# Expert weights of a second ffn: a ring of four in its loop, or all 32 loaded a stage earlier

## The diff under test

The weights of all 32 experts get their own places on chip. SyncE starts their loads in attention1, four experts in each of the steps k = 0 to 7, and ffn1 loads rows alone. TensorE waits once for all weights, ahead of the first `turn`; its loop over experts is unrolled in Python. SyncE's wait for `dn_full` goes. To make room, four buffers that only ffn0 uses are allocated in that stage, and the buffer `odd` of the final sum lies over part of the gate and up weights.

```diff
@@ -120,11 +120,11 @@
     sp.dma_start(g.ffn1_x[:, r, :, :], xe[bass.ds(e * CAP1, CAP1), :].rearrange("(a p) d -> p a d", p=128)).then_inc(arrived, 16)
 
 
-def load_weights1(sp, g, w, e, r, arrived):
-
-    sp.dma_start(g.ffn1_wgu[:, r, :, :], w["L1_ffn_w_gate_up"][bass.ds(e, 1), :, :].rearrange(
-        "e (c p) i -> p (e c) i", p=128)).then_inc(arrived, 16)
-    sp.dma_start(g.ffn1_wdn[:, r, :], w["L1_ffn_w_down"][bass.ds(e, 1), :, :].rearrange("e i d -> (e i) d")).then_inc(arrived, 16)
+def load_weights1(sp, g, w, e):
+
+    sp.dma_start(g.ffn1_wgu[:, e, :, :], w["L1_ffn_w_gate_up"][e, :, :].rearrange(
+        "(c p) i -> p c i", p=128)).then_inc(g.ffn1_sems[f"w_in{e % RING1}"], 16)
+    sp.dma_start(g.ffn1_wdn[:, e, :], w["L1_ffn_w_down"][e, :, :]).then_inc(g.ffn1_sems[f"w_in{e % RING1}"], 16)
 
 
 def within(b):
@@ -819,6 +819,10 @@
         def ps(name):
             return ctx.enter_context(nc.psum_tensor(name, [128, 512], F32))
 
+        g.wraw = sb("wraw1", [128, 4, DC, D])
+        g.graw = sb("graw", [E1, D])
+        g.wd = sb("wd", [128, DC])
+        g.woT = sb("woT", [128, DC, D])
         h, cst = g.h, g.cst
         ident = cst[:, C_ID:C_ID + 128]
         SLOTS = 8
@@ -1470,8 +1473,6 @@
             sp.dma_start(swd[:, :], w["L1_ffn_shared_w_down"]).then_inc(sw_in, 16)
             for s in g.ffn1_sems.values():
                 sp.sem_clear(s)
-            for e in range(RING1):
-                load_weights1(sp, g, w, e, e, g.ffn1_sems[f"w_in{e}"])
 
             def step(s):
                 k = s.k
@@ -1483,6 +1484,9 @@
                     sp.dma_start(rows_of(out, k - 2, 1),
                                  h[:, bass.ds((k - 2) * (2 * D), 2 * D)].rearrange("p (t d) -> p t d", t=2)).then_inc(
                                      g.ffn1_sems["base_out"], 16)
+                if 0 <= k < 8:
+                    for e in range(4 * k, 4 * k + 4):
+                        load_weights1(sp, g, w, e)
 
             run_steps(sp, step)
             for q in range(HELD_ROWS):
@@ -1894,7 +1898,8 @@
         CHUNKS, HELD = 8, 8
         WIDE = JOINED // 128 // CHUNKS * D
         even = sb("even", [128, HELD, WIDE])
-        odd = sb("odd", [128, HELD, WIDE])
+        assert 2 * DC * 2 * I1 == WIDE
+        odd = wgu[:, 0:2 * HELD, :, :].rearrange("p (a e) c i -> p a (e c i)", a=HELD)
         hit = sb("hit", [128, 2, CT, K])
         part = sb("part", [128, 2, CT, K])
         dump = sb("dump", [128, CT])
@@ -1920,9 +1925,7 @@
                 sp.wait_ge(t_full, e - RING + 1)
                 sp.wait_ge(weighed, e - RING + 1)
                 sp.wait_ge(placed, e - RING + 1)
-                sp.wait_ge(dn_full, e - RING + 1)
                 load_rows1(sp, g, xe, e, r, x_in[r])
-                load_weights1(sp, g, w, e, r, w_in[r])
 
             with sp.Fori(1, E // RING) as i:
                 for r in range(RING):
@@ -1963,12 +1966,11 @@
                 mm.then_inc(t_full, 1)
 
             def up(e, r, i):
-                pe.wait_ge(w_in[r], 32 * i + 32)
                 pe.wait_ge(t_out, e + 1)
                 pe.wait_ge(a_set, e - 1) if not isinstance(e, int) or e > 1 else None
                 for n in range(2):
                     for c in range(DC):
-                        mm = pe.matmul(pgu[r % 2][:, CAP * n:CAP * n + CAP], wgu[:, r, c, I1 * n:I1 * n + I1],
+                        mm = pe.matmul(pgu[r % 2][:, CAP * n:CAP * n + CAP], wgu[:, e, c, I1 * n:I1 * n + I1],
                                        xT[:, r % 2, c, :], start=(c == 0), stop=(c == DC - 1))
                 mm.then_inc(gu_full, 1)
 
@@ -1976,10 +1978,12 @@
                 pe.wait_ge(a_set, e + 1)
                 pe.wait_ge(y_set, e - 1) if not isinstance(e, int) or e > 1 else None
                 for t in range(CT):
-                    mm = pe.matmul(pdn[r % 2][:, D * t:D * t + D], a[:, r % 2, 128 * t:128 * t + 128], wdn[:, r, :],
+                    mm = pe.matmul(pdn[r % 2][:, D * t:D * t + D], a[:, r % 2, 128 * t:128 * t + 128], wdn[:, e, :],
                                    start=True, stop=True)
                 mm.then_inc(dn_full, 1)
 
+            for r in range(RING):
+                pe.wait_ge(w_in[r], 32 * E // RING)
             turn(0, 0, 0)
             turn(1, 1, 0)
             up(0, 0, 0)
@@ -1989,7 +1993,7 @@
             turn(3, 3, 0)
             up(2, 2, 0)
             down(1, 1)
-            with pe.Fori(0, E // RING - 1) as i:
+            for i in range(E // RING - 1):
                 for r in range(RING):
                     e = RING * i + r
                     turn(e + RING, r, i + 1)
@@ -2151,21 +2155,17 @@
         xs = nc.dram_tensor("xs", (E0 * XROWS, XW), F32, kind="Internal").ap()
         ys = nc.dram_tensor("ys", (YROWS, D), F32, kind="Internal").ap()
         stage_attention0(nc, g, x, w, xe, acc, out)
-        g.wraw = sb("wraw1", [128, 4, DC, D])
-        g.graw = sb("graw", [E1, D])
-        g.wd = sb("wd", [128, DC])
         g.nbd = sb("nbd", [HT, 1])
         g.oscale = sb("oscale", [HT, 1])
         g.dcst = sb("dcst", [HT, C_END2])
         g.wqk = sb("wqk", [128, DC, D])
-        g.woT = sb("woT", [128, DC, D])
         g.wvo = sb("wvo", [128, DC, D + 1])
         g.gT = sb("gT", [128, DC, E1])
         g.yg = sb("yg", [HT, 2, 2, D])
         stage_ffn0(nc, g, w, xs, ys, xe, acc, out)
         g.ffn1_x = sb("ffn1_x", [128, RING1, CAP1 // 128, ROW])
-        g.ffn1_wgu = sb("ffn1_wgu", [128, RING1, DC, 2 * I1])
-        g.ffn1_wdn = sb("ffn1_wdn", [I1, RING1, D])
+        g.ffn1_wgu = sb("ffn1_wgu", [128, E1, DC, 2 * I1])
+        g.ffn1_wdn = sb("ffn1_wdn", [I1, E1, D])
         stage_attention1(nc, g, w, ys, xe, out)
         stage_ffn1(nc, g, w, xe, acc, out)
```

More of the change, by code:

```diff
@@ L1383, in stage_attention1 @@
         HELD_ROWS = 4
-        wraw, graw, wd, nbd, oscale, dcst, loaded = (
-            g.wraw, g.graw, g.wd, g.nbd, g.oscale, g.dcst, g.attention1_in)
+        nbd, oscale, dcst = g.nbd, g.oscale, g.dcst
         wqk, wvo, gT, yg = g.wqk, g.wvo, g.gT, g.yg
```

## The program it belongs to

```python
probs = jax.nn.softmax(x @ gate_w.T, axis=-1)            # 4000 tokens, 32 experts
topk_w, topk_idx = jax.lax.top_k(probs, 4)
topk_w = topk_w / jnp.sum(topk_w, axis=-1, keepdims=True)
...                                                      # up to C = 256 rows of each expert into buf
gu = jnp.einsum('ech,ehi->eci', buf[:, :C], w_gate_up)   # 256 -> 2 x 128
expert_out = jnp.einsum('eci,eih->ech', _silu_and_mul(gu), w_down)
...
routed = jnp.zeros_like(x).at[t_s].add(expert_out[e_s, slot] * gate)
shared = _silu_and_mul(x @ shared_w_gate_up) @ shared_w_down
return (routed + shared).reshape(b, s, h)                # and h + this
```

## Where the time went without the edit

| | before |
|---|---|
| median of 3 runs | 1255.39 us (1252.38 to 1256.25) |
| the profiled execution | 1256.97 us, its span 1255.1 us |
| granted TensorE clock, mean | 0.915 |
| busy share of the span: PE, DVE, ACT, POOL | 82%, 63%, 51%, 71% |
| DMA moved | 108.50 MB, mean 86 GB/s |

### Profiler output for the unedited kernel

How to read it: one execution, slowest core, us unless ns; L and a number is a source line. 1 busy time by engine, 2 the same in 40 slices (tenths; PEclk the granted TensorE clock), 3 DMA queues, 4 the chain that set the end, 5 groups by cost and what they waited for, 6 DMA issues and landing times. The chain is left out here.

```text
span 1255.1 us, 25256 instructions
## 1 busy us (share of the span) xinstructions
PE 1027.9 (82%) x6866; PEld 813.5 (65%) x6867; DVE 793.7 (63%) x3430; ACT 637.9 (51%) x1857; POOL 894.2 (71%) x926
## 2 busy tenths in 40 slices
PE   6679999999999999999867599948888885488840
PEld 3457777777777777777656477737776674466630
DVE  4676777777777777777478544437888876143423
ACT  2277777777777777777711133325565553122210
POOL 0788889999988989989437535514787878477870
PEclk9799999999999999999965699969999997699985
DMA  5100111101111112000072333232343211399979
GB/s 177 39 16 18 52 52 52 50 10 40 50 51 50 51 50 90 19 1 2 1 217 71 95 98 107 87 112 60 110 127 96 55 25 21 81 239 236 228 124 396
DMA packets 90589, 108.50 MB, mean 86 GB/s; under 512 B 25680, under 2 KB 76424, under 8 KB 90396
## 3 DMA queue, kind: packets, MB, share of 16 engines
q1 hardware_dynamic: 58380, 81.70, 20.2%
q0 software_dynamic: 31568, 25.51, 10.3%
q10 hardware_dynamic: 576, 0.53, 0.1%
HBM read 59.21 MB, written 57.58 MB: 93 GB/s over the span
## 5 line engine op out<-in xcount | busy, mean ns | idle before, releaser
L532 ACT ACTIVATE pr<-sm,nmax 125x125 f32<-125x125 f32 (+1 forms) x512 | 224.6, 443 | 7.5 <-DVE nmax L678 7.4
L778 POOL TENSOR_TENSOR pr<-pr,rinv 125x250 f32<-125x250 f32 (+1 forms) x256 | 203.1, 815 | 16.8 <-DVE rinv L685 16.8
L766 POOL TENSOR_TENSOR rot<-rot,cst 128x500 f32<-128x500 f32 x128 | 149.3, 1166 | 52.6 <-DVE rot L696 50.7
L1841 POOL DMA_INDIRECT xe<-c_xr,c_rowi x128 | 156.0, 1219 | 40.6 <-issue 37.3
L678 DVE CUSTOM_DVE_ANT_0 sm<-Sp,cst 125x125 f32<-125x125 f32 (+1 forms) x512 | 150.1, 350 | 45.7 <-issue 45.7
L539 ACT COPY prT<-PT 125x750 f32<-125x750 f32 x128 | 100.8, 787 | 127.0 <-PE PT L393 127.0
L393 PEld LDWEIGHTS PT<-cst,pr 125*125 125x125 f32 x768 | 93.9, 189 | 48.9 <-issue 47.8
L393 PE MATMUL PT<-cst,pr 125*125 125x125 f32 x768 | 117.3, 289 | 6.4 <-POOL pr L778 6.2
L384 PE MATMUL Sp<-kT,qT 64*125 64x125 f32 (+1 forms) x1024 | 117.7, 349 | 0.6 <-POOL qT L771 0.3
L422 PE MATMUL Pj<-wo,oT 128*125 128x256 f32 x768 | 101.5, 281 | 1.4 <-DVE oT L663 1.4
L422 PEld LDWEIGHTS Pj<-wo,oT 128*125 128x125 f32 x768 | 97.8, 186 | 5.6 <-DVE oT L663 1.6
(11 more groups left out here) (279 smaller groups left out, 2433.2 us busy)
## 6 DMA issues: line engine op xcount, KB each, us to landing
xe<-wraw SPq DMA_DIRECT2D x16, 530.0 KB, 4.9
ffn_x<-xe SPq DMA_DIRECT2D x32, 265.0 KB, 4.1
ffn_wgu<-in_L_ffn_w_gate_up_dram SPq DMA_DIRECT2D x32, 256.0 KB, 3.7
xin<-in_x_dram SPq DMA_DIRECT2D x16, 500.0 KB, 4.0
b_xg<-xs SPq DMA_DIRECT2D x39, 128.5 KB, 2.1
acc<-wraw SPq DMA_DIRECT2D x9, 512.0 KB, 5.8
b_w<-in_L_ffn_W_dram SPq DMA_DIRECT2D x16, 256.0 KB, 6.2
ffn_wdn<-in_L_ffn_w_down_dram SPq DMA_DIRECT2D x32, 128.0 KB, 4.3
```

The source lines that it names most:

```text
L532: e = act.activation(pr[:, t % 2, hd, c], sm[:, t % 2, hd, c], ACT.Exp, bias=nmax[:, t % 2, it, hd:hd + 1], scale=-1.0, accum_out=sums[:, ...
L766: pool.tensor_tensor(turned, turned, cst[:, C_SIN:C_SIN + N].unsqueeze(1).broadcast_to([128, 2, N]), ALU.mult).then_inc(rot_set, 1)
L778: e = pool.tensor_tensor(part, part, rinv[:, t % 2, :, it:it + 1].broadcast_to([HT, 2, HT * (it + 1)]), ALU.mult)
L1841: pool.indirect_dma_start(xe[:, :], bass.IndirectOffsetOnAxis(ap=rowi[:, q, it, c:c + 1], axis=0), xr[:, q, it, :], None, bounds_check=E * ...
```

## Timing with the edit

Run time went down by 1.1%.

The changed kernel takes 1242.34 us (median of 4 runs, 1236.49 to 1243.70), against 1253.89 us for the kernel before (now the median of 4 runs, 1251.46 to 1256.25). The ratio over all runs is 0.9892, 95% interval 0.9866 to 0.9918: faster by about 1.1% (the two medians alone differ by 11.6 us, 0.9%). The profiled execution took 1242.51 us, its span is 1240.7 us, 14.4 us less than before; that is more than the medians differ by, because the profiled execution of the kernel before lies 3 us above its median.

The account below looks back on a forecast made before the run. It took GpSimd's scatters in ffn1, each waiting until expert e-2's transfer had landed, to set the pace. 1255.4 us less 7 (ffn1's loop) plus 0.5 (attention1) gave about 1249 us, range 1242 to 1258.

Parts of the forecast that it names:

- The loads move to attention1 ... I take off 0.5 us: Attention1, eight of its sixteen steps: the weight loads moved there mostly hide, costing 0.5 us.
- nearly 1: Attention1: the DMA share rises from 0.44 to nearly 1 when 12.6 MB of weight loads move there.
- The strongest rival: Attention1: queued weights delay row fetches and scatters 1.5 us in each of eight steps, 12 us, 1260 us; slower: chance 0.12.
- The mechanism in ffn1's loop: ffn1's loop: without 28 weight loads, a pair of experts goes from 8.17 towards 7.42 us; 7 us gained.
- the floor: ffn1's loop: four indirect DMAs, two small additions and gaps fill GpSimd, so a pair goes no lower than 7.42 us.
- the eleven pairs from 1115.87 us on: ffn1's loop up to 1205.83 us: the pairs counted for the gain, at most about 8.3 us, taken as 7.
- writing out TensorE's loop moves nothing: ffn1's loop over experts on TensorE: unrolling it gains nothing, since TensorE isn't last there.
- The final sum: End of the kernel: the sum of even and odd parts stays as before.

## Looking back

### Why the prediction was right in direction and too small

The forecast was 1249 us: 7 us gained in ffn1's loop and 0.5 us lost in attention1, 6.5 us together. Measured were 1242.34 us against 1253.89 us for the kernel before, a gain of 11.6 us.

**The main cause of the gain has two parts, both of them weight loads that stood in the way.** With ffn1's 28 weight loads left out of the kernel before and nothing else, it took 1245.19 us instead of 1253.77, ratio 0.9935 (0.9907 to 0.9963): 8.6 us. With the other four experts' loads, which were issued ahead of attention1's first row fetch, moved behind it and nothing else, it took 1248.22 us, ratio 0.9956 (0.9936 to 0.9976): 5.5 us. Together that is 14.1 us by the medians and 1.1% by the ratios; the change itself gave 11.6 us by the medians, 1.1% by its ratio, and 10 to 17 us by the interval of that ratio.

**The step that failed: "The loads move to attention1 ... I take off 0.5 us".** It saw only the loads that the change adds to attention1, not the eight issues (1.5 MB) that the same diff takes away at its head. So attention1 was put down as 0.5 us slower where it became 5.5 us faster. At its head SyncE spent 3.9 us on issuing those eight loads, and the fetch of the third batch's rows, next in its order, was issued 4.0 us later than now. VectorE waited 6.95 us for it, and 1.81 us after the change; TensorE in turn idled 3.22 us for VectorE's product and then ran a while at 0.50 of its clock, its lower level of 1.2 GHz. From the first addition of fetched rows to attention1's first scatter it took 39.9 us before and 34.0 us after the change. About 3 of these 5.9 us go with the lower clock, which three of the four traces with the late fetch show and one doesn't. Putting just these loads back ahead of the fetch in the changed kernel gave 1247.28 us, so 4.9 us of the gain were lost by the medians. The trace of before showed it: among VectorE's waits at the start of attention1 the fetched rows stand with 7.1 us, 7.0 us of them at once. The forecast judged attention1 by a window of its steady part alone.

This delay isn't made up later, because GpSimd paces attention1 from its first scatter on: from there to the end of its last scatter it took 215.1 us before and 214.2 us after, and in these it waited for another engine only 5.8 and 5.4 us in all. In the traces of four further kernels, with the fetch late or early, the same stretch took 213.5 to 215.4 us. So all that starts the scatters later ends them later.

**The added loads cost nothing that shows, about as forecast.** DMA traffic between 840 and 945 us rose from 95 to 219 GB/s, its share between 910 and 940 us from 0.44 to 0.81 (the forecast said nearly 1), and a scatter landed in 6.1 instead of 4.5 us. Four slots hold the scattered rows, and rows are fetched two steps ahead: no wait of GpSimd for a DMA shows between its scatters, and VectorE's waits for fetched rows are 2.1 us in all. The timed runs agree: the changed kernel with the four experts' loads put back at the head, which has the other 28 experts' in attention1, took 1247.28 us (ratio to before 0.9908 to 0.9954), and the kernel before with those 28 left out altogether 1245.19 us (0.9907 to 0.9963). A cost of a microsecond or two would be within these intervals. The strongest rival, 1.5 us lost in each of eight steps, didn't happen.

**The mechanism in ffn1's loop was right, its size too small: 7 us forecast, 9.3 us in the profiled execution.** A pair of experts went from 8.17 to 7.44 us, close to the 7.42 us that the forecast named as the floor. The forecast counted the eleven pairs from 1115.87 us on and then took off more than a microsecond for the row loads that stay. Both were too careful: with the weight loads gone, the loop keeps its pace from the first experts on, and 32 scatters take 117.7 instead of 127.0 us. With the weight loads left out alone it was 117.3 us. The row loads still keep the DMA share at 0.86, but most transfers in the chain now land in 3.4 to 4.8 us, and one of 4.71 us was still followed by a pair of 7.42 us.

The Trainium skill, "DMA: Bandwidth & Descriptors", section "Issuing engines are not separate DMA queues", says that transfers started by different engines run on the same 16 DMA engines and interleave. The traces agree: after the change, which takes SyncE's weight loads away there, the median landing of GpSimd's scatters between 1100 and 1190 us was 3.9 and 4.0 us (into `acc` and `out`) and no longer 4.8 and 5.2 us. The same section of the Trainium skill says that the time to initiate a DMA is usually small beside the DMA itself. For one load the trace agrees: the eight at the head held SyncE 0.38 to 0.47 us each, and landed in a median of 3.4 us (256 KB) and 4.0 us (128 KB). Eight in a row add up: of the 5.15 us by which the third addition comes sooner after the first, 4.0 us are the time of issuing on SyncE, and 1.1 us the transfer.

**That writing out TensorE's loop moves nothing was right.** Alone it gave 1255.01 us, ratio 1.0004 (0.9982 to 1.0025).

**The final sum was nearly as before.** From the last scatter to the end it took 35.4 instead of 34.4 us.

### What to carry to other kernels

A diff that moves loads has two ends: look at the place they leave as closely as at the place they go to, and ask which small transfer stood behind them in the same issuing engine's order. A first transfer that feeds a stage belongs ahead of every prefetch: whatever part of a delay there reaches an engine that is then busy to the end of the stage is not made up. Where a chain alternates between a DMA's landing and its issue, a stretch of the same loop without the competing traffic gives the new pace, and it should be counted from the first turn to the last.

### What the runs showed of the hardware

The DMA share is not bandwidth. Without the weights the loop moved 143 instead of 223 GB/s from 1160 to 1180 us, yet the share fell only from 1.02 to 0.86. From 1100 to 1190 us after the change, GpSimd's queue took 58.1% of the 16 engines' time for 6.31 MB, the rows that are added in DRAM, and SyncE's queue 25.9% for 6.24 MB, here the queues of the kernel after in that stretch (packets, MB, share):

```profile
q0 software_dynamic: 6937, 6.31, 58.1%
q1 hardware_dynamic: 6255, 6.24, 25.9%
```

An idle time of TensorE of some 3 us at attention1's start was followed by a granted clock of 0.50 (1.2 GHz) in the kernel before (3.22 us idle) and by 1.00 (2.4 GHz) in the kernel with the loop's loads left out (3.14 us idle). The Trainium skill, "TensorE: Matmul & The Clock Gate", section "HAM oscillation — how this bites in real kernels", tells of waits for DMA after which TensorE runs slow again. The first trace agrees, the second doesn't. Why the two differ is left open. From the start of the first product after the idle time (`c_po`) to that of TensorE's next `c_psc` products it was 8.64 us in the first and 5.66 us in the second, 3 us apart, so a gain of 5 us at this place is read from the timed runs rather than from one trace.
